# One query buffer instead of two, and separate tiles for the low parts, in the relative-position stage of an attention and expert block

## What was changed

The two query buffers become one. The load of the next group's queries is issued by the DMA queue's engine between the stores of the two halves of a group, after a wait for all matmuls of the group. The high and low results, which shared one tile of 112 partitions (high at 0 to 47, low at 64 to 111), lie in tiles of their own, all at partitions 0 to 47. The thirds of the query tile are high, high, low instead of high, low, high; the mask of the position tables follows.

```diff
-        LOW_AT = 64
-        q_sb = [sb(f"q_sb{i}", [K3, HPT, S], F32R) for i in range(2)]
-        out_both = [room[0:LOW_AT + SIDE, :, :].bitcast(F32R), sb("out_both", [LOW_AT + SIDE, HPT, S], F32R)[:]]
-        out_hi = [o[0:SIDE] for o in out_both]
-        out_lo = [o[LOW_AT:LOW_AT + SIDE] for o in out_both]
+        q_sb = sb("q_sb", [K3, HPT, S], F32R)
+        out_hi = [room[0:SIDE, :, :].bitcast(F32R), sb("out_hi", [SIDE, HPT, S], F32R)[:]]
+        out_lo = [sb(f"out_lo{a}", [SIDE, HPT, S], F32R)[:] for a in range(2)]
...
             def load_q(g):
-                if g >= 2:
-                    sp.wait_ge(ps_ok, FILLS * (g - 1) + 1)
                 for part in range(Q_PARTS):
                     cols = slice(part * S // Q_PARTS, (part + 1) * S // Q_PARTS)
-                    for r, src in enumerate((qk_hi_d, qk_lo_d, qk_hi_d)):
-                        sp.dma_start(q_sb[g % 2][r * HD:(r + 1) * HD, :, cols].bitcast(F32),
-                                     src[g * P:(g + 1) * P, cols].rearrange("(h d) n -> d h n", d=HD)).then_inc(q_in[g % 2][part], 16)
-
-            load_q(0)
-            load_q(1)
-            for g in range(GROUPS):
+                    for r, src in enumerate((qk_hi_d, qk_hi_d, qk_lo_d)):
+                        sp.dma_start(q_sb[r * HD:(r + 1) * HD, :, cols].bitcast(F32),
+                                     src[bass.ds(g * P, P), cols].rearrange("(h d) n -> d h n", d=HD)).then_inc(q_in[part], 16)
+
+            def group(g, last=False):
                 for n, a in enumerate(ORDER):
                     half = FILLS // 2
+                    if n == 1 and not last:
+
+                        sp.wait_ge(ps_ok, FILLS * (g + 1) + 1)
+                        load_q(g + 1)
                     sp.wait_ge(r_hi, FILLS * g + half * (n + 1))
                     sp.wait_ge(r_lo, BANKS + FILLS * g + half * (n + 1))
...
-                if g + 2 < GROUPS:
-                    load_q(g + 2)
+
+            load_q(0)
+            for g in range(0, GROUPS - 1):
+                group(g)
+            group(GROUPS - 1, last=True)
...
-            pool.memset(neg_lo[2 * HD:3 * HD, :], -1.0).then_inc(mask_ok, 1)
+            pool.memset(neg_lo[HD:2 * HD, :], -1.0).then_inc(mask_ok, 1)
...
-                        part = f * CPB // (SIDE // Q_PARTS)
-                        pe.wait_ge(q_in[g % 2][part], 48 * (g // 2) + 48)
+                        pe.wait_ge(q_in[f * CPB // (SIDE // Q_PARTS)], 48 * g + 48)
```

More of the change, by code:

```diff
@@ L407, in phase_rel @@
         tab_ok = sem("tab_ok")
-        q_in = [[sem(f"q_in{n}_{i}") for i in range(Q_PARTS)] for n in range(2)]
+        q_in = [sem(f"q_in{i}") for i in range(Q_PARTS)]
         ps_ok = sem("ps_ok")
@@ L436, in _ @@
                     for o, d in ((out_hi, rel_hi_d), (out_lo, rel_lo_d)):
-                        sp.dma_start(d[g * HPT:(g + 1) * HPT, a * SIDE:(a + 1) * SIDE, :].rearrange("h r n -> r h n"),
+                        sp.dma_start(d[bass.ds(g * HPT, HPT), a * SIDE:(a + 1) * SIDE, :].rearrange("h r n -> r h n"),
                                      o[a].bitcast(F32)).then_inc(r_out[a], 16)
-                if g + 2 < GROUPS:
-                    load_q(g + 2)
+            load_q(0)
+            for g in range(0, GROUPS - 1):
+                group(g)
+            group(GROUPS - 1, last=True)
             for a in range(2):
@@ L469, in _ @@
                         last = pe.matmul(ps[0:SIDE, bank, n * NQ:(n + 1) * NQ],
-                                         tab[:, a, SIDE - 1 - c:REL - c], q_sb[g % 2][:, :, own], start=True, stop=True)
+                                         tab[:, a, SIDE - 1 - c:REL - c], q_sb[:, :, own], start=True, stop=True)
                     last.then_inc(ps_ok, 1)
```

## The computation

```python
q, k, v = (qkv[0], qkv[1], qkv[2])
attn = jnp.einsum('bqd,bkd->bqk', q * scale, k)
Rh = _rel_gather(rel_pos_h, H)
Rw = _rel_gather(rel_pos_w, W)
qr = q.reshape(B * nh, H, W, hd)
rel_h = jnp.einsum('bhwc,hkc->bhwk', qr, Rh)
rel_w = jnp.einsum('bhwc,wkc->bhwk', qr, Rw)
bias = (rel_h[..., :, None] + rel_w[..., None, :]).reshape(B * nh, S, S)
attn = jax.nn.softmax(attn + bias, axis=-1)
```

## Where the time went without the edit

| | |
|---|---|
| median of 3 runs | 2323.86 us |
| the profiled execution's own time | 2323.86 us |
| its span in the profile | 2321.8 us |
| TensorE busy | 2062.5 us (89%) |
| VectorE busy | 1448.4 us (62%) |
| ScalarE busy | 1500.7 us (65%) |
| GpSimd busy | 897.9 us (39%) |
| moved by the DMA queues | 250.54 MB, mean 108 GB/s |
| GB/s in slices 3 to 5 of 40 (58 us each, 116 to 290 us) | 226, 221, 165 |

### Its profile

One profiled execution on the slowest core, in us unless ns is written; L12 is line 12 of the kernel. 1 busy time (PEld: TensorE's weight loads), 2 busy tenths in 40 slices (PEclk: granted clock), 3 DMA queues, 4 the chain that ended last, 5 costly groups with the idle time before them and its releaser, 6 DMA issues. The chain is left out here.

```text
span 2321.8 us, 34179 instructions
## 1 busy us (share of the span) xinstructions
PE 2062.5 (89%) x11132; PEld 1800.9 (78%) x11132; DVE 1448.4 (62%) x2321; ACT 1500.7 (65%) x2533; POOL 897.9 (39%) x609
## 2 busy tenths in 40 slices
PE   6945269999999999999999999775599999999998
PEld 6922148888888888888888888664588888989997
DVE  5645379999989999999988998476523533020000
ACT  3345318888888888888888888712155555555554
POOL 0030113333333333333333333481446656555553
PEclk9955579999999999999999999977599999999999
DMA  6698773555455554555546553143323534211111
GB/s 214 224 226 221 165 152 64 110 105 116 81 107 110 105 114 77 114 110 104 112 66 129 105 105 83 43 157 116 117 74 110 174 81 135 43 41 29 30 30 16
DMA packets 92437, 250.54 MB, mean 108 GB/s; under 512 B 9400, under 2 KB 43672, under 8 KB 86884
## 3 DMA queue, kind: packets, MB, share of 16 engines
q1 hardware_dynamic: 80640, 227.11, 41.9%
q0 software_dynamic: 10672, 20.46, 5.4%
q10 hardware_dynamic: 960, 0.80, 0.1%
HBM read 182.81 MB, written 65.52 MB: 107 GB/s over the span
## 5 line engine op out<-in xcount | busy, mean ns | idle before, releaser
L883 DVE TENSOR_REDUCE mx<-ps_m 128x1 f32<-128x384 f32 x1212 | 642.2, 552 | 103.8 <-PE ps_m L738 98.4
L595 POOL TENSOR_TENSOR p_lo<-p_f,p_hi 128x768 fp32r<-128x768 f32 x216 | 402.2, 1862 | 713.1 <-ACT p_f L842 713.1
L836 ACT ACTIVATE p_hi<-ps_s 128x768 fp32r<-128x768 f32 x648 | 528.7, 816 | 137.0 <-PE ps_s L752 133.5
L842 ACT ACTIVATE p_f<-ps_s 128x768 f32<-128x768 f32 x648 | 525.9, 812 | 16.5 <-POOL p_lo L595 16.5
L738 PE MATMUL ps_m<-key_hi,query_hi 128*128 128x384 f32 x1240 | 420.1, 345 | 51.3 <-DMA query_hi<-rel_hi_d 39.8
L595 DVE TENSOR_TENSOR p_lo<-p_f,p_hi 128x768 fp32r<-128x768 f32 x432 | 422.6, 978 | 41.9 <-ACT p_f L842 40.9
L749 PE MATMUL ps_s<-query_hi,key_hi 128*128 128x384 f32 x1296 | 338.7, 342 | 9.8 <-DMA query_rest<-m_d 7.8
L762 PE MATMUL ps_o<-p_hi,val 128*65 128x384 f32 x1296 | 332.2, 337 | 8.2 <-POOL p_lo L595 7.9
L752 PE MATMUL ps_s<-query_rest,key_rest 121*128 121x384 f32 x1296 | 332.6, 338 | 0.0
L762 PE MATMUL ps_o<-p_lo,val 128*65 128x384 f32 x1296 | 332.0, 337 | 0.0
L738 PEld LDWEIGHTS ps_m<-key_hi,query_hi 128*128 128x128 f32 x1240 | 232.9, 189 | 96.0 <-DMA query_hi<-rel_hi_d 40.1
(11 more groups left out here) (246 smaller groups left out, 2256.0 us busy)
## 6 DMA issues: line engine op xcount, KB each, us to landing
query_rest<-rel_lo_d SPq DMA_DIRECT2D x36, 864.0 KB
query_rest<-qk_lo_d SPq DMA_DIRECT2D x36, 576.0 KB
query_rest<-qk_hi_d SPq DMA_DIRECT2D x36, 576.0 KB
query_hi<-rel_hi_d SPq DMA_DIRECT2D x12, 864.0 KB, 17.0
w_raw__19776<-w_u SPq DMA_DIRECT2D x12, 768.0 KB, 5.8
w_raw__19777<-w_u SPq DMA_DIRECT2D x12, 768.0 KB, 4.7
w_raw__19778<-w_u SPq DMA_DIRECT2D x12, 768.0 KB, 4.6
w_raw__19779<-w_u SPq DMA_DIRECT2D x12, 768.0 KB, 4.5
```

The source lines that it names most:

```text
L595: engine.tensor_tensor(p_lo[r][:], p_f[idx % 2], p_hi[r][:].bitcast(F32), ALU.subtract).then_inc(lo_done(0, idx)[0], 1)
L836: act.activation(p_hi[r][:], ps_s[:, bank:bank + 2, 0:TB], ACT.Exp).then_inc(hi_ok, 1)
L842: act.activation(p_f[idx % 2], ps_s[:, bank:bank + 2, 0:TB], ACT.Exp).then_inc(f_ok, 1)
L883: dve.tensor_reduce(mx[s // TILES][:, s // 3 % 6, col:col + 1], ps_m[:, c, 0:TB], AX.X, ALU.max).then_inc(mx_ok, 1)
```

## Measured

The edit cost 1.3% of the run time.

The kernel after takes 2353.73 us (median, 2351.37 to 2358.06) against 2322.38 us (2319.97 to 2329.1) for the kernel before on the same chip: ratio 1.0133, 95% interval 1.0106 to 1.0158, 31 us slower. The forecast, made from the 2323.86 us that were known of the kernel before, was 2333 us, with a range from 2321 to 2344.

What follows compares the result with a forecast made beforehand. Transfers of nine 3.5 MB blocks, 16.3 us each, were taken to bound the changed stage; the last strided half starts 10 us later, taken as +9 on 2323.86 us, giving 2333 us, range 2321 to 2344.

Steps and rivals of the forecast that it cites:

- The low parts only change partitions, and that costs nothing: Stage of the position products: copies and matmuls keep their shapes, low parts only change partitions; cost nothing.
- The single query buffer costs about 10 us: Last strided half, its store and attention start 10 us later behind the late load; taken as +9 us.
- The way there: Blocks of 16.3 us in sequence: first store lands at 164 us, load at 181, strided store at 197.
- the early landing forecast for 164 us: Group 0's first store, issued at 147.81 us and no longer behind a load, lands at 164 instead of 176.
- the wait for the group's last matmul: Second group's load, formerly run while group 0 was computed, now waits for group 0's last matmul, at about 163 us.
- A strided half waits for the store of the same half of the group before, and that store stands behind the load: Landing of that store delays a strided half; group 1's starts at about 199 us, the last 10 us after 238.88.
- The order of the query tile's thirds costs nothing: Exchange of query and table thirds leaves the number of products; costs nothing.
- The way to a faster kernel: Transfers at 266 GB/s, 13.3 us a block: last strided half near 231 us, kernel about 2316; chance of faster 0.07.
- the forecast's main sum: Changed stage: stores and loads in turn, about 2 us completion per strided store; +10 us, taken as +9.

## Looking back

### Why the forecast was too low: the partitions of the low results, not the load

The change made the kernel 31 us slower (ratio 1.0133). The main cause is that the low results (what is left of a product after its high part, made by VectorE; ScalarE's copies are the high results) moved from partitions 64 to 111 to partitions 0 to 47, where the high results are stored from as well. With this alone undone the kernel took 2332.55 us, 21.2 us less than the 2353.73 of the kernel after (ratio 1.0060, 1.0040 to 1.0081; by the ratios it is 17 us less). With both results together at 64 to 111 it took 2351.02 us (1.0130, 1.0115 to 1.0146). The transfers of the changed stage, that of the position products, show it: in a stretch where two pairs of stores were in flight they moved 174 GB/s with both at 0 to 47, 184 with both at 64 to 111, and 249 with the low results at 64 and the high ones at 0.

1. **The low parts only change partitions, and that costs nothing: wrong.** This is the step that failed. It took a store for its bytes, 3.5 MB a pair at the pace of the query load (16.3 us), wherever in SBUF (the on-chip memory that the stores read) they come from. ScalarE and VectorE indeed don't mind: ScalarE's copies of a strided half last 15.6 to 16.0 us in every kernel, and VectorE's strided subtractions take 0.79 us on average before and 0.81 after. The stores do, once they back up: the low store of the second contiguous pair landed after 37.3 us, and after 28.7 with the low results put back at 64 to 111. The Trainium skill states, on the page "SBUF — State Buffer", section "Door 1: The DMA port swizzle (why `[64,N]` ≈ `[32,N]`)", that a partition's DMA port follows from bits of its number, that partitions 0 to 63 reach eight ports and 64 to 127 the other eight. This trace agrees as far as a time can: both results on one side were slow on either side (2353.73 and 2351.02 us), one on each side fast (2332.55 us). No run here counted the load of a port, and none put the two on different partitions of one side, so the ports as the reason are not shown. The same page says in "Can I just issue two DMAs to hit both halves?" that two concurrent transfers, one on each half, gained only 6% over one and serialize. For a pair with nothing ahead of it the runs are near that: the first low store landed after 24.8 us with shared partitions and 23.6 with split ones, 5% less. For pairs that back up the runs differ, 249 against 174 GB/s, and the measurement decides.

2. **The single query buffer costs about 10 us: right in size, and in part by luck.** With the buffer and its late load alone changed the kernel took 2332.86 us, ratio 1.0042 (1.0027 to 1.0057), where 2333 was forecast, and the last strided half (the copies of the third group's column products) started at 250.33 us, where about 249 was forecast. So the load explains a third of the 31 us. The next step says where luck comes in.

3. **The way there was only partly right.** The forecast gave a pair of stores 16.3 us and let loads and stores follow one another. With the single buffer as the only change, the low store of the first pair landed 23.6 us after its issue, so the early landing forecast for 164 us never came; it was at 173. In return the load and the strided pair behind it together took less than forecast: from the landing of the contiguous pair ahead of them to that of the strided pair it was 29 us the first time and 30 the second, where the forecast's terms make some 35. The two errors nearly cancelled. The forecast also laid the cost on the wait for the group's last matmul. With two buffers and no such wait, but each load still issued behind the contiguous pair of stores of the group before, the kernel took 2329.9 us (ratio 1.0034, 1.0019 to 1.0049), not told apart from the single buffer. What mostly costs is that the loads are no longer ahead of the stores.

4. **A strided half waits for the store of the same half of the group before, and that store stands behind the load: right.** Both late strided halves of the kernel after waited for that store of the low results, 16.3 and 19.4 us. With the load moved behind that store the contiguous halves waited for the load instead, 39 and 40 us, and the kernel took 2369.21 us.

5. **The order of the query tile's thirds costs nothing: right as far as seen.** The two runs that have the low results at 64 to 111, one with the old order of the thirds and the shared tiles, the other with the new order and separate tiles, took 2332.86 and 2332.55 us (ratios 1.0042 and 1.0060, whose intervals overlap).

6. **The way to a faster kernel**, transfers at the 266 GB/s of one 20 us stretch throughout, did not come. Over the whole stage they moved 205 GB/s before and 174 after; with the low results back at 64 to 111 they moved 194. So the larger part of the lost rate is the partitions' of step 1. The 231 us that this case gave for the last strided half also left out the 2 us that the forecast's main sum adds for the completion of each store; with them its own terms make about 236 us, and the kernel hardly faster than before.

By the medians the partitions take 21 of the 31 us, and what is left, 10 us, is what the buffer's late load costs when it alone is changed. The partitions cost without the late load too: in the kernel before, with its two buffers, moving only the contiguous half's low results to partitions 0 to 47 gave ratio 1.0074 (1.0050 to 1.0098), 12 to 23 us. Why that is more than half of the 21 us is open. The trace of that kernel shows 8 us of it: both contiguous halves, which already waited 13 to 14 us for the low store of the group before, waited 4 us longer each.

### What to carry to other kernels

In a stage that transfers fill, the partitions of a tile are part of its cost. Two results that are stored together are better kept apart, one at partitions 0 to 47 and one at 64 to 111, even if engines have to write across, when more than one pair of stores is in flight; here that was worth about 20 us, where the stage took 157 us before the change. An edit that leaves every instruction's shape alone, a tile moved to other partitions, deserves a term of its own in the sum if its transfers back up. And one part of a change may cost just the time that was forecast for the whole while another costs twice as much, so the parts are timed singly before the total is explained.

### What the runs showed of the hardware

- A pair of 1.7 MB stores from 48 partitions takes 24 to 25 us with nothing ahead of it in the kernel after (the low store landed after 24.8 us in the first pair and 23.8 in the last). The first load of the same bytes to 96 partitions, with only three small table loads ahead of it, took 18.6 us from its first issue to the matmuls of its last quarter, and its quarters came 4.08 us apart in the kernel before (16.3 us for four). In the second half of the last pair the DMA share falls, from 0.91 at 293 to 297 us to 0.43 at 305 to 309.6 us.
- Split partitions hardly change that (23.6 and 22.8 us for the low store of the first and last pair). The split shows where more is in flight: 28.7 us against 37.3 behind another pair, 28.1 against 31.9 for the first pair of the kernel before, beside a query load.
- A busy share of the DMA engines is not a rate: 0.96 went with 184 GB/s and 0.97 with 249.
